# Casting 48 of 64 expert weight chunks to bf16 copies in DRAM during attention

### What does this kernel compute?

```python
# per core: x is (2048, 1024) f32; 8 heads of 2 x 128; 16 experts, 256 tokens each
x = x + layernorm(diff_attention(layernorm(x)))      # Wq, Wk, Wv, Wo in f32
h = layernorm(x)
probs = softmax((silu(h @ router_w1) @ router_w2).T) # 16 experts x 2048 tokens
weights, idx = top_k(probs, 256)                     # per expert
xin  = h[idx]                                        # 16 x 256 x 1024
gate = silu(xin @ w1[e]); value = xin @ w2[e]        # w1, w2: 16 x 1024 x 2048 f32
y    = (gate * value) @ w3[e]                        # w3: 16 x 2048 x 1024 f32
x = x + layernorm(scatter_add(idx, y * weights))
```

### What does the change do?

48 of the 64 chunks (from chunk 5 on, all but every fifth) are cast in attention by DMAs from DRAM to DRAM, issued by GpSimd: one chunk before the first head and one more in each block of attention, with at most four in flight. The loads of wq, wk and wv stay on the same queue, between the casts. In the expert stage SyncE loads those 48 chunks from the bf16 copies; the other 16 chunks are cast on loading by GpSimd, as before.

```diff
+    sc_w = [nc.dram_tensor(f"sc_w{i}", [E * NDC, 128, 4096], BF16, kind="Internal") for i in range(3)]
...
+    CAST = [c for c in range(E * NDC) if c >= RING and c % RING != RING - 1]
+
+    def cast_chunk(g, n):
+        c = CAST[n]
+        if n >= 4:
+            g.wait_ge(cast_out[n % 4], 48 * (n // 4))
+        for i, w in enumerate((w1, w2, w3)):
+            g.dma_start(sc_w[i].ap()[c], w.ap()[c]).then_inc(cast_out[n % 4], 16)
...
     def attn_pool(g):
...
-        for h in range(1, H):
-            if h >= 2:
-                g.wait_ge(vg_t, 16 * (h - 1))
-                g.dma_start(s_wv[h % 2][:], w_heads[2].ap()[h]).then_inc(wv_in[h % 2], 16)
-            g.wait_ge(qk_t, 16 * (h - 1) + (8 if h > 1 else 16))
-            g.dma_start(s_wq[:], w_heads[0].ap()[h]).then_inc(wq_in, 16)
-            g.wait_ge(qk_t, 16 * h)
-            g.dma_start(s_wk[:], w_heads[1].ap()[h]).then_inc(wk_in, 16)
-        g.wait_ge(qk_t, 16 * H)
-        g.wait_ge(vg_t, 16 * H)
-        for h in range(H):
-            g.dma_start(s_woT[:, h * 2048:(h + 1) * 2048], w_heads[3].ap()[h]).then_inc(wo_in, 16)
+        g.wait_ge(xst_v, NT)
+        cast_chunk(g, 0)
+        g.wait_ge(qk_t, 16)
+        g.dma_start(s_wq[:], w_heads[0].ap()[1]).then_inc(wq_in, 16)
+        g.dma_start(s_wk[:], w_heads[1].ap()[1]).then_inc(wk_in, 16)
+        for n in range(8 * H):
+            h, o = divmod(n, 8)
+            if o == 0 and 1 <= h < H - 1:
+                g.wait_ge(vg_t, 16 * h)
+                g.dma_start(s_wv[(h + 1) % 2][:], w_heads[2].ap()[h + 1]).then_inc(wv_in[(h + 1) % 2], 16)
+            if o == 3 and h + 2 < H:
+                g.wait_ge(qk_t, 16 * (h + 1) + 8)
+                g.dma_start(s_wq[:], w_heads[0].ap()[h + 2]).then_inc(wq_in, 16)
+            if o == 6 and h + 2 < H:
+                g.wait_ge(qk_t, 16 * (h + 2))
+                g.dma_start(s_wk[:], w_heads[1].ap()[h + 2]).then_inc(wk_in, 16)
+            if o == 0 and h == H - 1:
+                g.wait_ge(qk_t, 16 * H)
+                g.wait_ge(vg_t, 16 * H)
+                for k in range(H):
+                    g.dma_start(s_woT[:, k * 2048:(k + 1) * 2048], w_heads[3].ap()[k]).then_inc(wo_in, 16)
+            if n + 1 < len(CAST):
+                g.wait_ge(av_t, 8 * n + 1)
+                cast_chunk(g, n + 1)
...
+    def ffn_sync(y):
+        for n, c in enumerate(CAST):
+            y.wait_ge(cast_out[n % 4], 48 * (n // 4 + 1))
+            y.wait_ge(y_t, c - RING + 1)
+            y.dma_start(s_w1c[c % RING][:], sc_w[0].ap()[c]).then_inc(w1b_in[c % RING], 16)
+            y.dma_start(s_w2c[c % RING][:], sc_w[1].ap()[c]).then_inc(w2b_in[c % RING], 16)
+            y.dma_start(s_w3c[c % RING][:], sc_w[2].ap()[c]).then_inc(w3b_in[c % RING], 16)
...
-            load_chunk(g, c)
+            if c not in CAST:
+                load_chunk(g, c)
...
         proj_sync(y)
+        ffn_sync(y)
```

More of the change, by code:

```diff
@@ L241, in build_program @@
     sc_t, exp_s, av_t, ov_v = sem("sc_t"), sem("exp_s"), sem("av_t"), sem("ov_v")
+    cast_out = [sem(f"cast_out{i}") for i in range(4)]
     rms_v, rms_s, otil_v, tr_t, tr_v = sem("rms_v"), sem("rms_s"), sem("otil_v"), sem("tr_t"), sem("tr_v")
@@ L259, in build_program @@
     w3_in = [sem(f"w3_in{i}") for i in range(RING)]
+    w1b_in = [sem(f"w1b_in{i}") for i in range(RING - 1)]
+    w2b_in = [sem(f"w2b_in{i}") for i in range(RING - 1)]
+    w3b_in = [sem(f"w3b_in{i}") for i in range(RING - 1)]
     oh_v, idx_t, idx_v = sem("oh_v"), sem("idx_t"), sem("idx_v")
@@ L1075, in turn_vector, with weights_there @@
         ins.then_inc(xgt_v, 1)
+    def weights_there(t, cast_in, plain_in, c):
+        if c < RING or c % RING == RING - 1:
+            t.wait_ge(cast_in[c % RING], 16 * (c // RING + 1))
+        else:
+            t.wait_ge(plain_in[c % RING], 16 * (c // RING))
     def ffn_tensor(t):
@@ L1096, in down @@
         def down(c):
-            t.wait_ge(w3_in[c % RING], 16 * (c // RING + 1))
+            weights_there(t, w3_in, w3b_in, c)
             if c % NDC == 0 and c:
@@ L1112, in ffn_tensor @@
             e = c // NDC
-            t.wait_ge(w1_in[c % RING], 16 * (c // RING + 1))
+            weights_there(t, w1_in, w1b_in, c)
             if c % NDC == 0:
@@ L1126, in ffn_tensor @@
                 down(c - 1)
-            t.wait_ge(w2_in[c % RING], 16 * (c // RING + 1))
+            weights_there(t, w2_in, w2b_in, c)
             if c % NDC == 1 and e + 2 < E:
```

### Where does the old version spend its time?

One profiled execution on the slowest core, in us unless ns is written; L12 is line 12 of the kernel. 1 busy time (PEld: TensorE's weight loads), 2 busy tenths in 40 slices (PEclk: granted clock), 3 DMA queues, 4 the chain that ended last, 5 costly groups with the idle time before them and its releaser, 6 DMA issues.

```text
span 2815.7 us, 41090 instructions; the slowest of 8 cores (2795.4 to 2815.7 us)
## 1 busy us (share of the span) xinstructions
PE 2086.9 (74%) x15169; PEld 1485.4 (53%) x15328; DVE 980.6 (35%) x2482; ACT 829.0 (29%) x1099; POOL 209.8 (7%) x294
## 2 busy tenths in 40 slices
PE   4699999999999999899329757666566665665640
PEld 2377777777777777644126545444344444444430
DVE  3444545454545453345562212102112111111106
ACT  4355555545455556645201000000000000000004
POOL 0000000000000000000012110111111111111000
PEclk9799999999999999987559878778788787788775
DMA  5500000000000003074578999999999999999987
GB/s 148 157 9 16 9 16 9 16 9 16 9 16 16 1 2 61 1 180 126 102 132 139 173 173 172 169 174 171 171 174 171 170 173 172 173 171 172 176 200 255
DMA packets 60597, 309.82 MB, mean 110 GB/s; under 512 B 8530, under 2 KB 9076, under 8 KB 35828
## 3 DMA queue, kind: packets, MB, share of 16 engines
q0 software_dynamic: 40608, 243.55, 51.6%
q1 hardware_dynamic: 18432, 62.92, 6.7%
q10 hardware_dynamic: 1364, 0.70, 0.1%
HBM read 479.39 MB, written 46.14 MB: 187 GB/s over the span
## 4 chain that ended last, share of the span: by engine, by line
PE 68%; another core or an unknown queue 15%; DVE 6%; issue 3%; DMA 3%; DVEq 2%; ACT 2%; ACTq 1%; POOL 0%; POOLq 0%; SPq 0%
PE pA L610 17%; PE pG L1089 12%; PE pS L530 8%; PE pY L1104 7%; PE pV L1089 7%; PE pF L564 7%; PE pF L576 3%; PE pao L769 2%; DMA s_w1c<-w 1%; DVEq L334 1%; PE pF L418 1%; PE pH L398 1%; DVE s_bn L333 1%; PE pFT L541 1%
## 5 line engine op out<-in xcount | busy, mean ns | idle before, releaser
L718 ACT ACTIVATE s_et<-pS,s_bias 128x1024 bf16<-128x1024 f32 x512 | 570.1, 1114 | 466.6 <-PE pS L530 464.8
L1089 PE MATMUL pG<-s_xgT,s_w1c 128*128 128x256 bf16 x2048 | 346.1, 349 | 454.4 <-DMA s_w1c<-w 452.8
L610 PE MATMUL pA<-s_v,s_et 128*128 128x257 bf16 x4096 | 547.0, 274 | 17.8 <-DVE s_oc L635 8.0
L1089 PEld LDWEIGHTS pG<-s_xgT,s_w1c 128*128 128x128 bf16 x2048 | 252.2, 125 | 546.9 <-issue 468.4
L610 PEld LDWEIGHTS pA<-s_v,s_et 128*128 128x128 bf16 x4096 | 388.7, 98 | 133.1 <-issue 60.7
L1141 ACT ACTIVATE s_gs<-pG 128x512 bf16<-128x512 f32 x128 | 76.4, 597 | 1183.1 <-PE pG L1089 1183.1
L530 PE MATMUL pS<-s_qt,s_kt 128*128 128x256 bf16 x2048 | 308.5, 273 | 0.5 <-ACT s_et L718 0.5
L1173 DVE TENSOR_TENSOR s_hb<-pV,s_gs 128x512 bf16<-128x512 f32 x128 | 88.4, 691 | 605.1 <-PE pV L1089 602.8
L1089 PE MATMUL pV<-s_xgT,s_w2c 128*128 128x256 bf16 x2048 | 234.0, 273 | 0.0
L1104 PE MATMUL pY<-s_w3c,s_hb 128*128 128x512 bf16 x960 | 221.0, 383 | 4.9 <-DMA s_w3c<-w 1.1
L1089 PEld LDWEIGHTS pV<-s_xgT,s_w2c 128*128 128x128 bf16 x2048 | 200.4, 98 | 36.6
(11 more groups left out here) (201 smaller groups left out, 1656.2 us busy)
## 6 DMA issues: line engine op xcount, KB each, us to landing
s_w1c<-w POOLq DMA_DIRECT2D x64, 1024.0 KB, 72.9
s_w2c<-w POOLq DMA_DIRECT2D x64, 1024.0 KB, 78.9
s_w3c<-w POOLq DMA_DIRECT2D x64, 1024.0 KB, 84.7
s_xstage<-x SPq DMA_DIRECT2D x16, 512.0 KB, 6.3
sc_acc<-s_zero SPq DMA_DIRECT2D x16, 512.0 KB, 8.7
s_xr<-x SPq DMA_DIRECT2D x16, 512.0 KB, 5.3
sc_x<-s_x SPq DMA_DIRECT2D x16, 512.0 KB, 3.8
s_x2f<-sc_x SPq DMA_DIRECT2D x16, 512.0 KB, 36.8
```

What stands on the lines that cost most here:

```text
L610: ins = t.matmul(pA[qt][:, 0:257], s_et[q % 4][:, i * 256 + qt * 128: i * 256 + qt * 128 + 128], s_v[h % 2][:, kt * 257:(kt + 1) * 257], s ...
L718: s.activation(s_et[q % 4][:], pS[q % 2][:], AF.Exp, bias=s_bias[:, h % 2:h % 2 + 1], scale=SCALING).then_inc(exp_s, 1)
L1089: ins = t.matmul(banks[f // 2][:, (f % 2) * 256:(f % 2 + 1) * 256], wc[c % RING][:, f * 1024 + j * 128: f * 1024 + j * 128 + 128], xgT[:, ...
```

### How fast was the old version?

| | |
|---|---|
| median of 3 runs | 2812.49 us (2810.66 to 2814.04) |
| profiled execution, its own time | 2817.21 us |
| span of its slowest core (core 6) | 2815.7 us (cores 2795.4 to 2815.7) |
| TensorE matmul busy | 2086.9 us, 74% |
| DMA, cast loads on GpSimd's queue q0 | 243.55 MB, 51.6% of 16 engines |
| DMA, plain copies on SyncE's queue q1 | 62.92 MB, 6.7% |
| HBM read, written | 479.39 MB, 46.14 MB |

### What was predicted before the run?

The experts were taken as bound by the cast loads, attention by TensorE's pace. From 2812 us, 440 us less in the experts and 570 us more of waits in attention gave 2940 us, range 2740 to 3080.

### Faster or slower?

Run time went up by 5.8%.

The change makes the kernel slower: 2976.98 us against 2811.68, a ratio of 1.0584 (95% interval 1.0566 to 1.0602). The forecast was 2940 us, in a range of 2740 to 3080.

What follows compares the result with a forecast made beforehand.

Steps and rivals of the forecast that it cites:

- The gain in the experts: Experts: five chunks read 19 MB in place of 31; 13.3 us a chunk, 7.6 us off some 57 chunks, about 440 us.
- The cost of a cast chunk: Attention: a chunk reads 6.3 MB and writes 3.1 MB in HBM, at about 350 GB/s together 27 us.
- The strongest counter-reading in the forecast: Engines' read side sets 346 GB/s: cast to DRAM 18.2 us, head waits 25 us, about 2520 us; chance of faster 0.22.
- The wait of a head: Attention, heads 1 to 6: each waits for wv behind the casts, 216 + 9 - 130 = 95 us, 570 us in all.
- TensorE's work on a head: Attention: TensorE sets the pace, a head takes (570 + 467)/8 = 130 us, a block 16.2 us.

### Why was the prediction right?

**The main cause.** Casting 48 chunks in attention costs more time there than the bf16 copies give back in the experts. A head's eight casts and three weight loads, all on GpSimd's one DMA queue, keep the DMA engines full (share 1.00) for 238.7 us, while TensorE took 135.6 us for such a head before. The next head's wv, behind the casts on that queue, lands 112 us after its issue, and TensorE, which works in program order, waits: six times, 575.1 us in all. Attention grew by 593.8 us and the experts shrank by 442.0; the median went from 2811.68 to 2976.98 us. With the loads left as changed and the casts taken out, the kernel took 2381.76 us and attention the 1052 us of before, so the casts are what costs.

**The gain in the experts.** The forecast was 440 us, from fewer bytes read: 13.3 us a chunk, near what TensorE itself needs, 7.6 us less for some 57 chunks. Measured were 442.0 us, 13.0 us a chunk (833.0/64) in place of 19.9 (1275.0/64): 6.9 us less for all 64. That the total fits so closely is luck, as the two factors were off by about a tenth in opposite directions. The two parts of the gain are the wait for w1, which fell from 453 to 73 us, and the w1 matmuls after it, which took 253 us in place of 346. Together they are 473 us; some of it went back into waits that grew, as for w2 (11.5 us). Before, the w1 matmuls often started at a lower clock: after one wait of 13.1 us the granted clock was 0.50 for the first 4 us (1604 to 1608 us) and 1.00 from 1611 to 1614 us.

**The cost of a cast chunk.** The forecast took 27 us, from about 350 GB/s for HBM reads and writes together, the most that any stretch before had shown. Measured: with some 9 us for the head's own loads (3 x 1.05 MB read), (238.7 - 9)/8 = 28.7 us. The bytes of a head, 24 x (2.10 + 1.05) + 3 x 1.05 = 78.6 MB, come to 329 GB/s. That both directions count was shown by replacing the casts with bf16 copies of one chunk, which write as much and read half: a head took 166.9 us in place of 238.7, and the kernel 2555.91 us, where a limit on writes alone would have changed nothing and a limit on reads alone would have left no wait. The copies move 320 GB/s in both directions together (53.5 MB in 166.9 us), with the DMA engines at a share of 0.92. That it was the reads and not the cast itself is argued, not shown by a run of its own: a chunk cast on loading to SBUF before read 6.3 MB and wrote nothing to DRAM, and at 173 GB/s written that is 18.2 us, or 346 GB/s, no slower than the copies. The strongest counter-reading in the forecast was that the read side alone sets the pace, so that a cast chunk to DRAM takes these 18.2 us too and a head waits 25 us; the chunk took 28.7 us and the head waited about 101. The Trainium skill's HBM Reference, Specifications, gives about 358 GB/s as a core's share of its memory; the runs here agree with it as a ceiling, at 320 to 350 GB/s.

**The wait of a head.** The forecast was 95 us at each of six heads, 570 in all. Measured were 106, 97, 102, 101, 101 and 68 us, 575.1 in all. The last is short because only seven casts remained before it. That these sums agree within 1% is partly luck, for three errors offset each other. A chunk took 28.7 us and not 27, which adds some 14 us to each wait. TensorE's work on a head was put at 130 us, the mean of all eight heads of attention; the heads that wait are longer, 135.6 us before and about 137.5 after (238.7 less a wait of 101.2), which takes some 7 us off each wait. And the last wait had one cast fewer before it. One term was left out: attention grew by 19 us beyond its waits (593.8 - 575.1). Matmuls right after a wait ran slower (the longest of the 4096 matmuls on v took 422 ns, against 284 before). In the first 8 us behind the six waits the granted clock was 0.63, 0.80, 0.83, 0.80, 0.76 and 0.69, and in the 16 us behind each of these 1.00; 8 us times what is missing to 1.00 comes to about 12 us, an estimate from these clocks. The other 7 us stay open. Of the 37 us between the forecast and the measured time, 24 are attention's growth of 593.8 us in place of 570.

**Rate, and not place.** The strongest other reading was that wv was only issued too late: the change put it one block ahead of its use, where it had a whole head before. Issuing it a head earlier, with all the casts kept, removed the wait for wv but left 494 us of waits for wq and wk, which are next in the same queue, and 2931.01 us. Slack is used up once; a queue that is short by 100 us at every head isn't helped by it. With the casts taken out and wv still one block ahead, attention was back at 1052.5 us. The opposite case, half the casts at the same place, needs about 4 x 28.7 + 9 = 124 us a head, under TensorE's 135.6: the waits for wv fell to 12.7 us and the kernel took 2632.32 us, against 2814.41 of the kernel before beside it.

**What stays open.** Whether the 320 to 350 GB/s is set by the memory or by something in a core's own path to it was not tried: all eight cores ran the same casts at the same time in every run.

### What carries over to other kernels?

Idle DMA time in one stage is a budget to be counted in bytes in both directions: a cast from DRAM to DRAM reads 2 bytes for each byte that it writes, where the load it replaces also read 2, and the copy is read again later. Compare the time that the moved transfers need with the time of the stage, period by period. Below that point the prefetch cost this kernel little: with half of the casts, attention grew by 5 to 41 us, depending on the core, and the kernel took 2632 us against 2814. Beyond it, with all 48 casts, the excess landed on the critical path, and attention grew by 594 us. Small loads that the critical engine waits for lose their short latency behind bulk transfers in the same queue (6.5 us to land became 112.6): ask whether more slack or fewer bytes is what is missing.

### What did the runs show of the hardware that was not expected?

The granted clock in the waits of attention is the lower of TensorE's two levels (0.50, 1.2 GHz, with no matmul running), but the waits being long and few, the restarts cost little, about 12 us by the estimate above. These are the 8 us behind the first wait and the 16 us behind those, with the granted clock third from the end:

```profile
389.30:397.30 8.00, 7.93 (x39) 5.02 (x40) 1.13 (x3) 1.11 (x1) 0.00 (x0) 0.63 1.04 119
397.30:413.30 16.00, 16.00 (x129) 11.98 (x127) 8.73 (x25) 8.26 (x10) 1.46 (x3) 1.00 0.97 106
```

In the experts before, where waits were short and came with nearly every chunk, the mean clock from 2000 to 2400 us was 0.81 and the w1 matmuls ran at a median of 373 ns; after, from 2060 to 2900 us, it was 0.93:

```profile
2060.00:2900.00 840.00, 732.10 (x5820) 537.80 (x5817) 217.83 (x280) 77.71 (x129) 112.40 (x92) 0.93 0.96 258
```

The same stretch shows the DMA engines as full as before (0.96 against 1.02) while 258 GB/s are written in place of 173: the busy share of the engines doesn't tell how many useful bytes they move.
